# A one-core transformer layer: weighted expert sums and the second step of the norms go from GpSimd to VectorE, clearings move behind the first splits, twelve matmuls of a cleared tile are added, and the job table is replaced

**Profile.** The page is one execution under the profiler, slowest core; times in us unless marked ns, Lnnn a source line. Parts: engine busy times, 40 slices in busy tenths (PEclk is TensorE's granted clock), DMA queues, the critical chain, the costliest instruction groups (busy, mean ns, idle before and its releaser), DMA issues.

```text
span 249.8 us, 4913 instructions
## 1 busy us (share of the span) xinstructions
PE 207.9 (83%) x1906; PEld 107.7 (43%) x1906; DVE 144.0 (58%) x359; ACT 107.2 (43%) x148; POOL 106.9 (43%) x220
## 2 busy tenths in 40 slices
PE   4679848947999979999999999998999739695951
PEld 3425214226335335554556555675654314241421
DVE  7996765441347877656589787633373232424481
ACT  3234306614566413755585876496733101111110
POOL 8996271010230015603301010013079999899935
PEclk9999999995599655958999999999999977979595
DMA  6930153550000000000000000000000000000001
GB/s 146 359 142 0 32 61 49 63 59 5 0 0 3 0 0 5 2 5 0 5 5 3 1 4 3 5 6 3 0 4 0 4 1 0 0 0 11 0 0 32
DMA packets 3910, 6.34 MB, mean 25 GB/s; under 512 B 880, under 2 KB 1640, under 8 KB 3888
## 3 DMA queue, kind: packets, MB, share of 16 engines
q1 hardware_dynamic: 3888, 6.03, 10.8%
...
## 4 chain that ended last, share of the span: by engine, by line
PE 50%; POOL 22%; DVE 11%; DMA 6%; issue 4%; ACT 3%; SPq 2%; POOLq 0%; DVEq 0%; ACTq 0%
POOL b_room L1147 8%; DMA q_stack_A<-mrow_A 6%; PE y L594 6%; PE w L497 6%; PE t L382 5%; PE t L544 4%; PE y L559 4%; POOL ctx_room L1151 4%; PE w L486 3%; PE t L517 3%; PE w L489 3%; POOL ctx_room L1150 3%; PE w L470 2%; PE y L577 2%; DVE mneg L805 2%
## 5 line engine op out<-in xcount | busy, mean ns | idle before, releaser
L963 ACT ACTIVATE probs<-t 128x1024 f32<-128x1024 f32 x60 | 59.2, 1025 | 31.4 <-PE t L544 14.6
L805 DVE TENSOR_REDUCE mneg<-w 128x1 f32<-128x512 f32 x64 | 41.9, 686 | 9.6 <-PE w L497 9.0
L670 PE MATMUL t<-w1T,x1T 128*128 128x512 f32 x64 | 38.5, 688 | 5.3 <-DVE first L889 3.7
L1094 POOL CAST mpart<-mneg 128x8 bf16<-128x8 f32 (+1 forms) x9 | 1.7, 194 | 64.2 <-DVE mneg L805 48.5
L1002 ACT ACTIVATE part_c<-t 128x512 f32<-128x512 f32 x16 | 9.6, 598 | 41.8 <-PE t L671 41.8
L790 DVE TENSOR_REDUCE mneg<-w 128x2 f32<-128x512 f32 x32 | 20.6, 687 | 9.3 <-PE w L470 8.6
L497 PE MATMUL w<-k_stack_c,q_stack_C 48*128 48x512 bf16 x64 | 23.0, 444 | 1.0 <-DVE mneg L798 0.5
L798 DVE TENSOR_REDUCE mneg<-w 128x2 f32<-128x512 f32 (+1 forms) x24 | 16.2, 689 | 7.9 <-PE w L489 7.4
L670 PEld LDWEIGHTS t<-w1T,x1T 128*128 128x128 f32 x64 | 12.8, 217 | 15.1 <-issue 8.2
L594 PE MATMUL y<-probs,v_c 128*32 128x128 f32 x512 | 17.9, 284 | 0.0
L517 PE MATMUL t<-q_stack_A,k_stack_a 51*128 51x256 bf16 x64 | 9.9, 398 | 8.1 <-DMA q_stack_A<-mrow_A 8.1
...
## 6 DMA issues: line engine op xcount, KB each, us to landing
...
q_stack_C<-mrow_C SPq DMA_DIRECT2D x16, 3.0 KB
...
```

What stands on the lines that cost most here:

```text
L670: nc.tensor.matmul(o, x2T[:, (2 * b + q) * P:(2 * b + q + 1) * P], w1T[:, e, :], start=True, stop=False)
L805: emptied(V.tensor_reduce(out=mneg[:, mb_of[("C", b, q, p // 4)], at:at + 1], in_=o[:], axis=AX.X, op=ALU.max, negate=True), src)
L963: emptied(A.activation(probs[:, n % NPT, :], o[:], ACT.Exp), src)
```

**Timings so far.**

- profiled execution: 251.63 us, its span 249.8 us
- PE (matmul) busy: 207.9 us, 83% of the span
- DVE (VectorE): 144.0 us, 58%
- ACT (ScalarE): 107.2 us, 43%
- POOL (GpSimd): 106.9 us, 43%
- granted TensorE clock, mean: 0.879 of 2.4 GHz

**Computes.**

```python
x = _layernorm(x + attn(x)); x = _layernorm(x + xattn(x, ctx)); x = _layernorm(x + ffn(x))
# _layernorm: (x - m) / sqrt(v + 1e-5)
# ffn: out = sum over e of ((a * sigmoid(b)) @ Wo.T + bo) * comb[..., e]
```

**Change tried.**

`ORDER` is replaced as a whole. Four edits to the code go with it.

1. All sixteen weighted sums are aD jobs on VectorE; aP and its buffer `weighted` are gone. Each aD but the first of a tile waits for the one before it at its start, and no longer for itself at its end.
2. New VectorE jobs lA, lX, lO apply the norm; GpSimd's rA, rX, rO end after the reciprocal deviation, with a semaphore `s_rstd`.
3. VectorE clears a tile `still` near its start. TensorE's job N with a count (N1, N2, N3) multiplies it by itself into a PSUM tile, 128 x 512 bf16, and no one reads the result. Seven such jobs make twelve matmuls.
4. b1's parts lie in other rooms (`b1_part` is a list now).

In the table, GpSimd's clearings oc, ob, om and bs come behind the splits sA00 and sA01, and bp comes second; SyncE's mA00 and mA01 come before all K jobs; KC comes before the first scores; VC0, VC1, YA00, YA01, ZA0 and WA0 come before UA10; some evacuations and shift copies change between ACT and VectorE.

```diff
     "pe": """
-        JQA0:w0 JKA0:w1 VA:w2 JKA1:w0 RQA00:t0 RKA0:w1 JQA1:w0 SA011:w1 SA010:w2 RQA01:t0 SA031:w2 SA020:w1 RKA1:w0 RQA10:t1
-        SA030:w2 SA001:w0 SA051:w1 RQA11:t0 SA021:w2 SA000:w0 KC:t1 TA00:w0 SA050:w2 SA060:w1 SA071:w2 SA061:w1 SA070:w2
-        SA131:w0 SA040:w1 SA041:w2 SA130:w1 SA150:w2 SA110:w1 SA121:w2 TA01:w1 UA00:t1 UA01:t0 SA111:w1 SA160:w2 SA120:w0
-        UA02:t1 SA141:w1 SA100:w0 UA03:t0 SA151:w1 UA04:t1 SA101:w0 SA161:w2 UA05:t0 PA000 UA06:t1 PA001 TA10:w0 UA07:t0
...
-        GL00:w1 UB113:t1 YB10:w0 F000:t0 F001:t0 YC11:w1 GL01:w2 ZX10:w0 PB110 WX10:w0 F002:t1 F003:t1 PB111 PB112 XX10:w0 PB113
-        GL10:w0 F100:t1 F101:t1 F004:t0 F005:t0 F102:t1 F103:t1 F104:t0 F105:t0 F106:t1 F107:t1 YB11:w0 F010:t0 F011:t0 ZX11:w0
-        F012:t1 F013:t1 WX11:w0 F014:t0 F015:t0 GT10:w0 F016:t1 F017:t1 XX11:w0 OU10:w1 F006:t0 F007:t0 GL11:w1 F110:t1 F111:t1
-        F112:t0 F113:t0 GT01:w1 F114:t1 F115:t1 OU01:w1 GT00:w0 F116:t0 F117:t0 OU00:w0 GT11:w1 OU11:w1""",
+        N3:w0 JQA0:w0 JQA1:w1 JKA0:w2 JKA1:w0 RQA00:t0 RQA01:t1 RKA0:w2 KC:t0 SA030:w1 SA031:w2 SA001:w0 SA011:w1 SA020:w0
+        RQA11:t0 SA000:w2 SA021:w1 SA010:w0 RQA10:t0 RKA1:w0 VC0:w2 VA:w1 SA051:w0 TA00:w1 SA050:w0 SA041:w1 SA060:w0 SA040:w1
+        SA070:w0 SA061:w1 UA00:t1 SA071:w0 SA110:w1 UA01:t0 UA02:t1 SA171:w0 SA121:w1 TA01:w2 UA03:t0 SA100:w0 SA101:w2 SA111:w1
+        PA000 PA001 UA04:t0 SA161:w0 UA05:t1 SA120:w1 SA160:w2 UA06:t0 SA130:w1 SA131:w0 UA07:t1 SA151:w2 SA170:w1 SA141:w2
+        PA010 PA011 SA140:w0 TA10:w2 YA01:w1 YA00:w2 SA150:w0 VC1:w1 ZA0:w2 N1:t0 WA0:w2 TA11:w1 UA10:t1 UA11:t0 N2:w0 UA12:t1
+        N2:w1 XA0:w1 UA13:t0 JQC0:w1 JKB0:w2 JQB0:w0 PA100 UA14:t0 RQC00:t1 PA101 RKB01:t0 SC0021:w0 RQB00:t1 SC0011:w0
+        SC0031:w2 RQB01:t0 SC0010:w0 SC0001:w1 SC0020:w2 UA15:t1 SC0110:w0 RQC01:t0 SB0010:w2 SC0000:w1 SC0030:w0 RKB00:t1
+        SC0071:w2 SC0041:w1 UA16:t0 SC0060:w0 UA17:t1 SB0001:w2 TC000:w0 SC0050:w1 SB0011:w2 SC0121:w1 SC0051:w0 PA110 SC0101:w2
...
+        GL01:w0 WX10:w2 UB111:t0 UB112:t1 PC113 UB113:t0 XX10:w2 F010:t1 F011:t1 YC11:w0 F012:t0 F013:t0 GL00:w0 GL10:w1 F014:t1
+        F015:t1 F016:t0 F017:t0 PB110 PB111 PB112 PB113 F100:t1 F101:t1 YB11:w0 F000:t0 F001:t0 ZX11:w0 F102:t1 F103:t1 WX11:w0
+        GT01:w1 F104:t0 F105:t0 F002:t1 F003:t1 XX11:w1 F004:t0 F005:t0 GL11:w1 F006:t1 F007:t1 F110:t0 F111:t0 OU01:w1 F112:t1
+        F113:t1 GT00:w1 F114:t0 F115:t0 F106:t1 F107:t1 F116:t0 F117:t0 OU00:w1 GT10:w0 N1:w2 OU10:w0 N2:w2 GT11:w2 N1:t0
+        OU11:w2""",
     "dve": """
...
+        zX01 lX00 lX01 cXX01 GM01 zX10 lX10 GD01 nC11 f010 GM00 GM10 aD010 f012 aD012 f014 aD014 GD00 f016 aD016 GD10 nB11 f100
+        aD100 f000 aD000 zX11 cGT01 f102 aD102 lX11 f104 aD104 f002 aD002 GM11 f004 aD004 GD11 f006 aD006 oX01 f110 aD110 lO01
+        f112 aD112 f114 aD114 f106 aD106 f116 aD116 oX10 oX00 oX11 lO10 lO00 lO11""",
     "pool": """
-        ib om ov ob bs xr oc bp kc0 sA01 kc1 kc2 kc3 sA11 rA0 xA0 sC000 rA1 xA1 gKB1 sB00 gQC1 sC010 sC011 gQB1 sB01 sC100 sC101
-        rX01 rX00 gp00 rX10 gp01 aP000 aP002 gp10 aP004 aP100 aP102 aP104 aP106 aP010 rX11 aP012 aP014 rO10 aP016 gp11 aP006
-        rO01 rO00 rO11""",
+        ib bp ov xr kc0 sA00 kc1 kc2 kc3 sA01 oc ob om bs sA11 rA0 xA0 sC000 sB00 sC001 rA1 xA1 sC010 gQC1 gQB1 gKB1 sC101 sB10
+        sC110 sC111 rX00 rX01 rX10 gp01 gp00 gp10 rX11 gp11 rO01 rO10 rO00 rO11""",
     "sp": """
-        w0 w1 w2 w3 w4 w5 w6 w7 K00 K10 K02 K12 mA00 bb mA01 K01 K11 K03 K13 K05 K15 K04 K14 mA10 mA11 mC000 mC001 mB00 mC010
-        mC011 mB01 mC100 mC101 mB10 mC110 mB11 mC111 st10 st01 st00 st11""",
+        w0 w1 w2 w3 w4 w5 w6 w7 mA00 mA01 K00 K10 K02 K12 K01 K11 K03 K13 K05 K15 K04 K14 bb mA10 mA11 mC000 mB00 mC001 mC010
+        mB01 mC011 mC100 mC101 mB10 mC110 mC111 mB11 st01 st10 st00 st11""",
...
-        b1_room = sb("b1_room", [P, 3, 2 * HF], BF16)
-        b1_part = b1_room[0:E]
+        b1_low = sb("b1_low", [E, 2 * HF], BF16)
+        b1_room = gT[0:E, 2:4, :].rearrange("e t n -> e (t n)").bitcast(BF16)
+        b1_part = [b1_room[:, 0:2 * HF], b1_room[:, 2 * HF:4 * HF], b1_low[:]]
         warm, zero = sb("warm", [P, 1]), sb("zero", [P, 1])
+        still = sb("still", [P, 2 * T], BF16)
...
-        weighted = b1_room[:].rearrange("p r n -> p (r n)").bitcast(F32)[:, 0:2 * HF].rearrange("p (n h) -> p n h", n=2)
...
                 q0 = b * T
-                if kind in ("JQA", "JKA"):
+                if kind == "N":
+                    if once("still"):
+                        pe.wait_ge(s_still, 1)
+                    if fills[slot]:
+                        pe.wait_ge(free[slot], fills[slot])
+                    for _ in range(int("".join(map(str, job[1:])))):
+                        nc.tensor.matmul(region[slot][:, 0:2 * T], still[:, 0:P], still[:], start=True, stop=True)
+                elif kind in ("JQA", "JKA"):
...
             V.memset(warm[:], 0.0).then_inc(s_warm, 1)
+            V.memset(words(still[:]), 0.0).then_inc(s_still, 1)
             V.memset(zero[:], 0.0)
...
+                elif kind in ("lA", "lX", "lO"):
+                    p = kind[1]
+                    tiles = (2 * b, 2 * b + 1) if p == "A" else (2 * b + job[2],)
+                    dst = {"A": x1, "X": x2, "O": fin}[p]
+                    dve.wait_ge(s_rstd[p], nth[("r" + p,) + job[1:]])
+                    for t in tiles:
+                        ins = V.tensor_scalar(dst[:, t, :], z[p][:, t, :], mv[p][:, t, 0:1], rstd[p][:, t, 0:1],
+                                              ALU.subtract, ALU.mult)
+                    ins.then_inc(s_xn[p], 1)
...
@@ -892,6 +907,8 @@
                     _, b, q, e = job
                     if e == 0:
                         dve.wait_ge(s_comb, nth[("gp", b, q)])
+                    else:
+                        wait_gated(dve, b, q, e - 2)
                     wait_emptied(dve, ("F", b, q, e))
...
                             link(ins)
-                    ins.then_inc(s_gated["dve"], 1)
-                    dve.wait_ge(s_gated["dve"], nth[job])
+                    ins.then_inc(s_gated, 1)
...
                 link(G.tensor_scalar(rstd[p][:, tiles, 0], mv[p][:, tiles, 1], EPS_LN, None, ALU.add))
-                link(G.tensor_tensor(rstd[p][:, tiles, 0], rstd[p][:, tiles, 0], half_neg[:, 0:tiles.stop - tiles.start], ALU.pow))
-
-            def norm(p, tiles, dst):
-
-                for t in range(tiles.start, tiles.stop):
-                    ins = G.tensor_scalar(dst[:, t, :], z[p][:, t, :], mv[p][:, t, 0:1], rstd[p][:, t, 0:1], ALU.subtract, ALU.mult)
-                return ins
+                G.tensor_tensor(rstd[p][:, tiles, 0], rstd[p][:, tiles, 0], half_neg[:, 0:tiles.stop - tiles.start],
+                                ALU.pow).then_inc(s_rstd[p], 1)
...
-                elif kind == "aP":
-                    _, b, q, e = job
-                    if e == 0:
-                        pool.wait_ge(s_comb, nth[("gp", b, q)])
-                    wait_emptied(pool, ("F", b, q, e))
-                    src = gated[(nth[("f", b, q, e)] - 1) % NGATED]
-                    dst = gsum[:, 2 * b + q, :]
-                    for m in range(2):
-                        to = dst if e + m == 0 else weighted[:, m, :]
-                        ins = G.tensor_scalar(to, src[:, m, :], gate["comb"][:, 2 * b + q, e + m:e + m + 1], None, ALU.mult)
-                    link(ins)
-                    if e:
-                        link(G.tensor_tensor(dst, dst, weighted[:, 0, :], ALU.add))
-                    G.tensor_tensor(dst, dst, weighted[:, 1, :], ALU.add).then_inc(s_gated["pool"], 1)
-                    pool.wait_ge(s_gated["pool"], nth[job])
...
                     tiles = slice(2 * b + q, 2 * b + q + 1)
                     deviation("O", tiles)
-                    norm("O", tiles, fin).then_inc(s_xn["O"], 1)
...
-                    sp.wait_ge(s_xn["O"], nth[("rO", b, q)])
+                    sp.wait_ge(s_xn["O"], nth[("lO", b, q)])
```

More of the change, by code:

```diff
@@ L46 @@
-        SA171:w2 SA140:w0 SA170:w1 VC0:w2 PA010 PA011 TA11:w2 UA10:t0 UA11:t1 YA00:w2 YA01:w0 UA12:t0 VC1:w2 ZA0:w0 UA13:t1
-        UA14:t0 WA0:w0 UA15:t1 PA100 UA16:t0 PA101 UA17:t1 XA0:w0 JKB0:w0 JQC0:w2 JQB0:w1 PA110 PA111 RQC00:t1 YA10:w2 YA11:w1
-        SC0011:w0 RQB00:t1 SC0000:w1 RQB01:t0 SC0010:w0 SC0001:w1 RQC01:t1 SC0020:w0 SC0131:w1 RKB00:t0 SC0061:w0 SC0041:w2
-        RKB01:t1 SC0040:w0 SB0001:w2 SC0021:w0 SC0031:w2 SC0030:w0 SC0150:w2 ZA1:w0 SB0120:w2 WA1:w0 SC0051:w1 SC0060:w2
@@ L273, in build @@
         s_var = {p: sem(f"variance_{p}") for p in "AXO"}
+        s_rstd = {p: sem(f"rstd_{p}") for p in "AXO"}
         s_xn = {p: sem(f"normed_{p}") for p in "AXO"}
@@ L276, in build @@
         s_tanh, s_prod = sem("tanh_done"), sem("product_done")
-        s_gated = {e: sem(f"gated_sum_{e}") for e in ("dve", "pool")}
+        s_gated = sem("gated_sum")
         s_store = sem("stored")
@@ L1113, in _ @@
```

(4 more changed lines are left out.)

83 lines of the change are left out of this document (39 added, 44 removed).

**Predicted.** GpSimd's weighted sums were taken to pace the tail, TensorE the middle, and waits for shifts behind key-stack DMAs to idle the front. From 251.63 us, -0.9 + 2.1 - 2 - 0.5 - 14.7 - 0.5 = -16.5 gave 235.1 us, range 223 to 245.

**After the run.** New time over old: 0.884, so faster.

The changed kernel takes 223.66 us (median of four runs, 221.34 to 227.25) against 252.41 for the kernel before beside it; the ratio is 0.884, 95% interval 0.875 to 0.893. The forecast was 235.1 us with a range of 223 to 245: the direction was right, the time 11.4 us shorter than said, at the lower end of the range. Six later runs of the same kernel gave 221.29 to 237.36 us, median 235.54, beside a median of 256.2 for the kernel before (e11): how much the granted clock moves this kernel is a subject of its own further down. The profiled execution took 221.34 us, its span 219.4.

A forecast was written before the change was run, and what follows sets the result against it.

The forecast's parts named there:

- The tail: First gate matmul to last expert matmul: twelve weighted sums leave GpSimd, TensorE becomes the bound, 63.2 to 48.5 us, -14.7.
- the bubbles: Tail: TensorE waits at the handover between two tiles of two experts, put at 4.5 us, between 0 and 9.
- Rival (b): Tail: VectorE becomes the bound through products, sums and gate chains; 6 to 9 us more, 242 us; chance 0.18.
- The front: Up to the first cross score: it comes at 76.5 us instead of 77.40, -0.9, with TensorE idling some 9 us.
- Rival (a): Key stack does not hold back b=1 shifts, or middle keeps full clock; either 226 us, both 217; chance 0.24.
- the same 16 reductions: Front: reductions before the 16th maximum, which the key stack's clearing awaits, keep it at 32.5 us (31 to 35).
- The middle: First cross score to first gate matmul: deferred jobs +2.1, clock -2, norm step on VectorE -0.5 us.
- the clock term: Middle: the new order regains some of 24 us at the lower clock level; -2 us taken, bounds -11 and +11.
- The end: Behind the last expert matmul: the norm's 0.81 us GpSimd step becomes a 0.3 us VectorE step, -0.5 us.
- (c): Middle: the new order is worse, by dummies in the way or late jobs; +6 to +11, 241 to 246 us; chance 0.08.
- (d): Middle: after idling before UA10, TensorE stays at 1.2 GHz through most of it; slower than before, up to 270 us; chance 0.03.
- (e): Tail stays GpSimd's because gate work or variances remain there; 250 us; chance 0.01.

The follow-up runs named there:

- e11: The changed kernel once more with no further edit, six runs; median 235.54 us (221.29 to 237.36), beside 256.2 for the kernel before.
- e1: Kernel before with only the twelve GpSimd pairs of weighted sums made VectorE jobs, nothing else moved; ratio 0.924 of the kernel before.
- e2: Changed kernel with twelve of the sixteen weighted sums put back on GpSimd; median 257.79 us, beside 256.67 for the kernel before.
- e6: Changed kernel with GpSimd's clearings oc, ob, om and bs back at the head of its list; 226.63 to 238.75 us, ratio 0.909.
- e12: Changed kernel without any of the twelve still-tile matmuls (dummies), six runs; median 235.11 us (223.68 to 236.80).
- e3: Changed kernel with the key stack cleared early, four key DMAs issued before mA00 and two more before mA01; median 208.71 us, ratio 0.829.
- e9: e3 once more with no further edit, six runs; median 213.92 us (206.83 to 227.18).
- e10: e8 once more with no further edit, six runs on one chip with e9; median 224.50 us (214.04 to 231.24).
- e7: Changed kernel with the norms' second step back on GpSimd, behind the reciprocal deviation; 226.77 to 237.77 us, ratio 0.914.
- e8: e3 without the twelve still-tile matmuls (dummies), on another chip than e3; 219.94 to 225.89 us, ratio 0.891.

**Why the prediction was right, and where it was off.**

**The tail, forecast -14.7, measured -19.0.** Its mechanism stood: GpSimd off the path, TensorE the bound, 1.07 us an expert, the work of 44.0 us at 2.4 GHz found as 43.91 busy. That the two figures agree so closely is partly luck: the old set of jobs was 43.35 us of it (e1), and the new table adds the rest. The mis-sized term is the bubbles: 4.5 us were put on, 0.3 came. The handover between the two tiles fits into the 2.15 us, since the sum stands behind the product in VectorE's list and so does not delay the product that frees the tile; the product waited 1.8 us in all. Rival (b), VectorE as the bound, is refuted: 34.3 of 44.2 us busy (78%; 75% was forecast), and e1 has the same tail with another order. The clock was not a term of its own but came along: in the two profiled tails with the sums on GpSimd, where TensorE idles 12 and 16 us, it is 0.86 and 0.87 (e2), in the twelve others 1.00. Of the 19.0 us, 11.7 are idle time of TensorE that is gone and 7.3 are shorter busy time.

**The front, forecast -0.9, measured -6.0.** The wait was forecast in kind: key traffic one DMA per 2.1 us, the b=1 shift queued behind it, TensorE idle before UA10. Rival (a)'s first half is so refuted. The step that failed is "the same 16 reductions lie before it and they are VectorE-paced, so I keep 32.5": the split of the 16th maximum stood at 28.46. It contradicted the prediction's own paragraph before, that projections and splits come 3 us earlier; what comes earlier in front of 16 reductions moves their end too. The first shift was off by the same step: issued at 22.98 for 27.5, the first UA at 26.32 for 31. From there all is 4 us early: clearing done at 33.3 instead of 37.5, shift at 61.1 instead of 65. The last part, UA10 to the first cross score, was 10.3 us for 11.5. Hence also an idle of 14.48 us and not 9: TensorE reached the wait at 46.6, with the front shorter than thought. A key stack cleared earlier is one of the signs of being wrong that the prediction had named.

What made those 4 us are the quicker split steps of VectorE. e6 puts only the clearings back and has the 16th maximum's split at 32.85, as late as the kernel before (32.25), and there the loss is VectorE's own but for 0.4 us. TensorE's clock plays a small part: in e12, with quick splits but 22 selector matmuls in 1.66 us where the changed kernel has 24 in 1.07, the split comes at 29.63, 1.2 us later. How slow VectorE is beside a clearing differs between executions of one kernel. e3 and e9, on two chips, both clear the key stack from 2.30 us on; VectorE's copies beside it, in e3 and then in e9:

```profile
2.40 2.63 DVE L727 COPY sel<-ident 128x16 bf16<-128x16 bf16 x28
```

```profile
2.40 5.25 DVE L727 COPY sel<-ident 128x16 bf16<-128x16 bf16 x28
```

(e10, on e9's chip, has 2.62 like e3.) With these and its slower split steps e9 ends the splits at 16.00 instead of 12.20. Its selector matmuls are slower too, in e3 and then in e9:

```profile
7.80 1.07 PE L380 MATMUL t<-part_q,sel 32*128 32x256 bf16 x24
```

```profile
10.46 1.88 PE L380 MATMUL t<-part_q,sel 32*128 32x256 bf16 x24
```

The first cross score comes at 58.03 in e3 and at 64.63 in e9. Of these 6.6 us VectorE's chain accounts for 3.8; the other 2.8 come behind it, and no run tells what they are. So one profiled execution of each kernel measures the front to a few us only, as much as its term.

**The middle, forecast +2.1 - 2 - 0.5, measured -4.6.** Low clock fell from 24 to 13.3 us; at the 0.38 us per us found above that is -4.1, and the order itself is left with about -0.5; e7, at the same 0.88 as the kernel before, has 98.4 for 99.5. So at like clock the middle is nearly as long as before. The sign of the clock term was right and it lay within its bounds, but it is no property of the change: the same instructions had between 7 and 50 us at the lower level. The drop of 10.7 us of lower level is also just over the 10 that the prediction named as a sign of being wrong. Two errors sit in it. The price of "nearly half" was too high for this stream: cross-score matmuls of 48x512 take 0.39 us in the stretches at 1.00 and 0.60 in those at 0.50 (shortest 373 ns, longest 631), a third less and not half. And the bounds (+/-11) were meant for the change, while executions of one kernel span 16 us by themselves.

**Dummies.** With them and without them the changed kernel has the same median; with the early key stack an effect is not excluded (e8 to e10). And a stretch mostly at 1.2 GHz stands where TensorE is busy throughout (80 to 90 us of the changed kernel, in which cross-score matmuls take 0.60 us):

```profile
80.00:90.00 10.00, 9.96 (x59) 3.45 (x58) 7.03 (x11) 3.19 (x4) 0.87 (x6) 0.54 0.00 1
```

By the rule of the Trainium skill, "TensorE: Matmul & The Clock Gate", Part 1, that sustained matmul activity lifts the clock, this stretch would be at the higher level. In the tail the rule and the rows agree (1.00 where TensorE is busy throughout, 0.86 and 0.87 where it idles); in the middle it does not forecast the level. What sets the level there stays open.

**The end, forecast -0.5, measured -0.8**, though by e7 the norm step is worth 1.7 in the new order.

**The rivals and the total.** Rivals (c), (d) and (e) did not occur in the profiled execution. The slowest run of e11 (237 us) has the clock's part of (d), 14 us of it, in a kernel that stays faster than the one before. The cause named in (d), the idle ahead of UA10, is not needed for it: e10 spent 50 us of its middle at the lower level with no wait before UA10, and the changed kernel had 14.5 us of idle and only 13 us low. The measured total lies nearer to (a)'s 226 us than to the forecast, but not by (a)'s mechanism, since the shifts were held back and the middle did not keep the full clock. How far the total is off is in part luck: the first four runs had 221 to 227 us, the six of e11 a median of 235.5, next to the forecast's 235.1, with the same front, within 2 us, and the same tail.
